# Weights turned inside the polar iterations, 15 fitted steps for 18, and routing one iteration later

## What was changed

The block of weight turns goes. Its loads and turns move into the front's block: `w_scan`, `w_up`, the router and two chunks of x are loaded first; the query and router weights are turned at once into one tile `qr_t` of 256+16 columns; the other 19 turns (`turn_weights`) stand in iteration 1. The SP queue loads the third chunk and the `down` weights behind the first `xn_ready`.

The polar iteration has 15 steps with fitted coefficients; the last chunk has no step beside it. In each iteration PE forms queries and logits in one matmul of 272 columns, half of them ahead of the last product and half behind it; the square overwrites the gram's bank and the last product the bank of `xt`. ACT copies the gram, forms `gram_b` from PSUM and copies all queries. DVE begins each iteration with the route of the chunk before; normalise stands behind the update of `w_scan`. The last route stands alone at the end. Removed lines are in the listing above; the diff shows the new ones, with the removed ones where they are short.

```diff
-LIFT, LIFTS = (3.4445, -4.7750, 2.0315), 14
-CLOSE, CLOSES = (15 / 8, -10 / 8, 3 / 8), 4
-ITERS = LIFTS + CLOSES
+LIFT, LIFTS = (4.0560942602719985, -11.003514790278913, 7.840340906616833), 11
+POLISH = ((4.834936905613692, -10.89576241427288, 7.354617442172868),
+          (1.9898154959026761, -1.3680815817191756, 0.3838586896754321),
+          (1.8764869426475037, -1.2525139926617186, 0.37602668746645845),
+          (15 / 8, -10 / 8, 3 / 8))
+ITERS = LIFTS + len(POLISH)
...
+        ps03, ps47 = (ctx.enter_context(nc.psum_tensor(n, [P, 4 * 512], F32)) for n in ("ps03", "ps47"))
+        ps = [t[:, b * 512:(b + 1) * 512] for t in (ps03, ps47) for b in range(4)]
...
+        GRAM, XT, TURN, Q = 0, 1, (2, 3), (4, 5, 6, 7)
+        def turns_of(m):
+            return [mat_n[:, m, o, k * P:(k + 1) * P] for k in range(KC) for o in range(KC)]
+        turns = [(flat(v_t), turns_of(1))]
...
+        TURNS_IN = 1
-            with eng.Fori(0, LIFTS) as i:
-                iteration(i, LIFT, True, True)
-            with eng.Fori(LIFTS, CHUNKS - 1) as i:
-                iteration(i, CLOSE, True, True)
-            iteration(CHUNKS - 1, CLOSE, True, False)
-            with eng.Fori(CHUNKS, ITERS) as i:
-                iteration(i, CLOSE, False, False)
-        assert LIFTS < CHUNKS - 1 and CHUNKS < ITERS
+            for i in range(TURNS_IN + 1):
+                iteration(i, LIFT, True)
+            with eng.Fori(TURNS_IN + 1, LIFTS) as i:
+                iteration(i, LIFT, True)
+            for i in range(LIFTS, ITERS):
+                iteration(i, POLISH[i - LIFTS], True)
+            iteration(CHUNKS - 1, None, False)
+        assert ITERS == CHUNKS - 1
...
+                sp.dma_start(w_scan[:, :, :], w_scan_raw.rearrange("(k p) c -> p k c", p=P)).then_inc(raw_loaded, 16)
+                sp.dma_start(mat_n[:, 0, :, :], w_up.rearrange("(o p) c -> p o c", p=P)).then_inc(first_loaded, 16)
+                sp.dma_start(router_n[:, :], router_w).then_inc(first_loaded, 16)
                 load_x(0)
-                load_next(0)
+                load_x(1, xb_second, x_second_loaded)
+                sp.dma_start(mat_n[:, 1, :, :], w_v.rearrange("(o p) c -> p o c", p=P)).then_inc(w_loaded, 16)
+                sp.dma_start(up_n[:, 0:N_SHARED, :], shared_up.rearrange("s e h -> e s h")).then_inc(w_loaded, 16)
+                sp.dma_start(up_n[:, N_SHARED:, :], routed_up.rearrange("r e h -> e r h")).then_inc(w_loaded, 16)
+                sp.wait_ge(xn_ready, 1)
+                load_x(2)
+                for k in range(KC):
+                    sp.dma_start(down_n[:, 0:N_SHARED, k, :],
+                                 shared_down[:, k * P:(k + 1) * P, :].rearrange("s h e -> h s e")).then_inc(w_loaded, 16)
+                    sp.dma_start(down_n[:, N_SHARED:, k, :],
+                                 routed_down[:, k * P:(k + 1) * P, :].rearrange("r h e -> h r e")).then_inc(w_loaded, 16)
+                for g in range(G):
+                    sp.dma_start(ident_rows[:, g * C:(g + 1) * C],
+                                 identity.rearrange("(a c) -> a c", a=1).broadcast_to([P, C])).then_inc(idr_loaded, 16)
+                store_q(0)
+                sp.wait_ge(idr_loaded, 16 * G)
                 pad(0)
-                with sp.Fori(1, CHUNKS - 1) as i:
+                pad(1)
+                with sp.Fori(2, CHUNKS - 1) as i:
...
             def _(pool):
+                pool.memset(ones[:, :], 1.0).then_inc(const_ready, 1)
...
+                def queries(i, h):
+                    for t in range(2 * h, 2 * h + 2):
+                        for k in range(KC):
+                            mm = pe.matmul(ps[Q[t]][:, 0:C + N_ROUTED], xn_t[:, k, t * P:(t + 1) * P], qr_t[:, k, :],
+                                           start=(k == 0), stop=(k == KC - 1))
+                    mm.then_inc(q_ready[h], 1)
+                def turn_gates(i):
+                    pe.wait_ge(gate_ready, i + 1)
+                    for t in range(G):
+                        mm = pe.transpose(ps[TURN[1]][0:N_ROUTED, t * P:(t + 1) * P], gate[:, t, :], ident[:, :])
+                    mm.then_inc(gate_turned, 1)
+                def turn_weights():
+                    for h in range(2):
+                        pe.wait_ge(q_copied[h], TURNS_IN)
+                    pe.wait_ge(w_loaded, 16 * N_WLOADS)
+                    for n, (_, sources) in enumerate(turns):
+                        if n >= len(Q):
+                            pe.wait_ge(turn_copied[n % 2], (n - len(Q)) // 2 + 1)
+                        for j, s in enumerate(sources):
+                            mm = pe.transpose(ps[Q[n % len(Q)]][:, j * P:(j + 1) * P], s, ident[:, :])
+                        mm.then_inc(turned, 1)
+                    pe.wait_ge(turn_copied[0], (len(turns) + 1) // 2)
+                    pe.wait_ge(turn_copied[1], len(turns) // 2)
+                def iteration(i, _, polar):
+                    static = isinstance(i, int)
+                    if polar:
+                        pe.wait_ge(polar_x, i + 1)
+                        square_product(GRAM, w_scan, w_scan).then_inc(gram_ready, 1)
+                        for k in range(KC):
+                            for o in range(KC):
+                                mm = pe.transpose(ps[XT][:, k * C + o * P:k * C + (o + 1) * P],
+                                                  w_scan[:, o, k * P:(k + 1) * P], ident[:, :])
+                        mm.then_inc(xt_turned, 1)
+                    pe.wait_ge(xn_ready, i + 1)
+                    pe.wait_ge(gate_copied, i + 1)
                     for k in range(KC):
                         for t in range(G):
+                            mm = pe.transpose(ps[TURN[k]][:, t * P:(t + 1) * P], xn[:, t, k * P:(k + 1) * P], ident[:, :])
+                    mm.then_inc(xn_turned, 1)
+                    if polar:
+                        pe.wait_ge(gram_copied, i + 1)
+                        pe.wait_ge(poly_tmp, i + 1)
+                        square_product(GRAM, gram, gram).then_inc(gram2_ready, 1)
+                    pe.wait_ge(xn_copied_act, i + 1)
+                    pe.wait_ge(xn_copied_dve, i + 1)
+                    if not static or i > 0:
+                        turn_gates(i - 1)
+                        for h in range(2):
+                            pe.wait_ge(q_copied[h], i)
+                    if static and i == 0:
+                        pe.wait_ge(q_t_copied, 1)
+                        pe.wait_ge(router_copied, 1)
+                    if static and i == TURNS_IN:
+                        turn_weights()
+                    queries(i, 0)
+                    if polar:
+                        pe.wait_ge(xt_copied, i + 1)
+                        pe.wait_ge(poly_ready, i + 1)
+                        square_product(XT, xt, poly).then_inc(xb_ready, 1)
+                    queries(i, 1)
+                pe.wait_ge(const_ready, N_CONST + 1)
+                pe.wait_ge(first_loaded, 2 * 16)
+                for j, s in enumerate(turns_of(0)):
+                    mm = pe.transpose(ps[Q[0]][:, j * P:(j + 1) * P], s, ident[:, :])
+                mm.then_inc(first_turned, 1)
+                for k in range(KC):
+                    mm = pe.transpose(ps[Q[1]][:, k * N_ROUTED:(k + 1) * N_ROUTED], router_n[:, k * P:(k + 1) * P],
+                                      ident[0:N_ROUTED, 0:N_ROUTED])
+                mm.then_inc(first_turned, 1)
+                pe.wait_ge(sq_ready, 1)
+                pe.matmul(ps[GRAM][:, 0:1], ones[:, :], ss[:, :], start=True, stop=True).then_inc(ss_ready, 1)
                 iterations(pe, iteration)
...
+            def copy_turns(eng, copy, which):
+                for n, (dest, _) in enumerate(turns):
+                    if n % 2 == which:
+                        eng.wait_ge(turned, n + 1)
+                        copy(dest, ps[Q[n % len(Q)]][:, :]).then_inc(turn_copied[which], 1)
             @block.scalar
             def _(act):
                 act.sem_inc(xnt_stored, 16)
                 act.sem_inc(gate_stored, 16)
+                act.sem_inc(gate_copied, 2)
+                def copy_queries(i, h):
+                    act.wait_ge(q_ready[h], i + 1)
+                    nc.scalar.copy(X[:, bass.ds(i * G + 2 * h, 2), :],
+                                   ps47[:, :].rearrange("p (t c) -> p t c", t=G)[:, 2 * h:2 * h + 2, 0:C]).then_inc(q_copied[h], 1)
+                def exponentials(i):
+                    act.wait_ge(router_step, ROUTER_STEPS * i + 2)
+                    nc.scalar.activation(exps[:, :, :], shifted[:, :, :], ACT.Exp).then_inc(r_exp, 1)
+                def copy_gates(i):
+                    act.wait_ge(gate_stored, 16 * i + 16)
+                    act.wait_ge(gate_turned, i + 1)
+                    nc.scalar.copy(gate_t[:, :], ps[TURN[1]][0:N_ROUTED, :]).then_inc(gate_copied, 1)
+                    act.wait_ge(gate_copied, i + 3)
```

(118 more changed lines are left out.)

183 lines of the change are left out of this document (38 added, 145 removed).

## The computation

```python
xn = _layernorm(x, axis=-1)                      # x: (2, 4096, 256)
U, _, Vt = jnp.linalg.svd(W_scan_raw, full_matrices=False)
W = U @ Vt                                       # polar factor of a 256 x 256 matrix
q = xn @ W_up.T; v = xn @ W_v.T
q = _pscan2(q, W, identity)                      # 12 doubling steps over the sequence
Y = q * v @ W_proj.T
probs = softmax(xn @ router_w.T); gate = the 4 largest of 16, the rest zero
ffn = sum over 2 shared and 16 gated routed experts of gelu(xn @ up.T) @ down.T
out = x + Y + ffn
```

## Baseline

| | us |
|---|---|
| median of 3 runs (3124.7 to 3133.63) | 3125.02 |
| the profiled execution, its own time | 3125.64 |
| its span, first to last instruction | 3123.8 |
| PE waits for the weights until | 21.93 |
| first polar product at | 36.32 |
| first instruction of the scan's block at | 274.19 |
| busy in the span: PE, DVE, ACT, POOL | 2725.4, 2875.8, 2742.7, 1928.1 |

### Its profile

How to read it: one execution, slowest core, us unless ns; L and a number is a source line. 1 busy time by engine, 2 the same in 40 slices (tenths; PEclk the granted TensorE clock), 3 DMA queues, 4 the chain that set the end, 5 groups by cost and what they waited for, 6 DMA issues and landing times. The chain is left out here.

```text
span 3123.8 us, 58140 instructions
## 1 busy us (share of the span) xinstructions
PE 2725.4 (87%) x11920; PEld 2089.5 (67%) x11920; DVE 2875.8 (92%) x3609; ACT 2742.7 (88%) x15215; POOL 1928.1 (62%) x813
## 2 busy tenths in 40 slices
PE   6996898989898889989898989888998989898967
PEld 5885676766666666667676666666666666666656
DVE  4776999999999999999999999999999999999932
ACT  1222999999999999999999999999999999999951
POOL 0002667667676767676666666676766666666643
PEclk9998999999999999999999999999999999999989
DMA  5554334334343434343434344433434343434326
GB/s 159 157 154 108 92 95 129 101 115 115 108 122 106 123 96 127 90 132 97 126 101 117 112 113 117 112 118 101 122 95 128 98 128 99 122 108 120 97 95 239
DMA packets 129329, 366.56 MB, mean 117 GB/s; under 512 B 19761, under 2 KB 24129, under 8 KB 129089
## 3 DMA queue, kind: packets, MB, share of 16 engines
q1 hardware_dynamic: 123968, 347.17, 39.0%
q10 hardware_dynamic: 5120, 17.30, 1.4%
HBM read 216.02 MB, written 148.37 MB: 117 GB/s over the span
## 5 line engine op out<-in xcount | busy, mean ns | idle before, releaser
L692 POOL TENSOR_TENSOR r_rms<-ms,neg_half 128x16 f32<-128x16 f32 x192 | 654.8, 3411 | 418.7 <-ACT z_sq L886 418.7
L893 ACT ACTIVATE z<-z,r_rms 128x64 f32<-128x64 f32 x3072 | 753.1, 339 | 6.0 <-POOL r_rms L692 6.0
L886 ACT ACTIVATE z_sq<-z 128x65 bf16<-128x65 f32 x3072 | 741.3, 256 | 0.0
L782 PE MATMUL ps<-w_scan,both_t 128*128 128x256 f32 x3072 | 697.9, 380 | 0.7 <-ACT both_t L858 0.7
L1014 DVE TENSOR_TENSOR prod<-ps,s_exp 128x1536 f32<-128x1536 f32 x384 | 657.0, 1752 | 12.5 <-PE ps L782 6.5
L782 PEld LDWEIGHTS ps<-w_scan,both_t 128*128 128x128 f32 x3072 | 587.2, 191 | 82.0 <-ACT both_t L858 1.1
L886 ACT ACTIVATION_READ_ACCUMULATOR z_sq<-z 128x1 f32 x3072 | 611.1, 199 | 0.0
L804 PE MATMUL ps<-exp_xt,up_t 128*128 128x512 f32 x1152 | 549.8, 620 | 23.1 <-ACT exp_x L900 21.8
L866 ACT ACTIVATE prod_act<-prod_act 128x64 f32<-128x64 f32 x2304 | 553.1, 248 | 13.3 <-DVE prod_act L947 13.3
L701 POOL TENSOR_TENSOR both<-left,X 128x1024 f32<-128x1024 f32 x192 | 453.0, 2359 | 132.6 <-issue 81.8
L817 PE MATMUL ps<-down_t,hidden 128*128 128x256 f32 x2304 | 523.4, 379 | 0.0
(11 more groups left out here) (115 smaller groups left out, 3295.1 us busy)
## 6 DMA issues: line engine op xcount, KB each, us to landing
state<-X SPq DMA_DIRECT2D x404, 256.0 KB, 3.2
left<-state SPq DMA_DIRECT2D x384, 256.0 KB, 3.8
gate_all<-gate_dram SPq DMA_DIRECT2D x256, 256.0 KB, 4.2
xb<-in_L_attn_x_dram SPq DMA_DIRECT2D x16, 512.0 KB, 3.5
state<-ident_rows SPq DMA_DIRECT2D x16, 512.0 KB, 4.2
xnt_dram<-xn_t ACTq DMA_DIRECT2D x16, 512.0 KB, 3.6
exp_xt<-xnt_dram SPq DMA_DIRECT2D x16, 512.0 KB, 4.4
v_dram<-exp_x SPq DMA_DIRECT2D x16, 512.0 KB, 4.5
```

Source lines behind the costliest of these rows:

```text
L692: pool.tensor_tensor(r_rms[u % 2][:, :], ms[u % 2][:, :], neg_half[:, :], ALU.pow).then_inc(rms_ready, 1)
L782: mm = pe.matmul(ps[V_BANKS[t // 2]][:, (t % 2) * C:(t % 2 + 1) * C], both_t[u % 3][:, k, t * P:(t + 1) * P], w_scan[:, k, :], start=(k == ...
L886: ins = nc.scalar.activation(z_sq[:, j, :], z[u % 2][:, j, :], ACT.Square, scale=(1 + j % LANES) * HD ** -0.5, accum_out=ms[u % 2][:, j:j ...
L893: ins = nc.scalar.activation(z[u % 2][:, j, 0:HD], z[u % 2][:, j, 0:HD], ACT.Copy, scale=r_rms[u % 2][:, j:j + 1])
```

## Expected

PE was taken as nearly full, its one wait being for DVE's route. Front 183.5 plus tail 19.4 put the scan's block at 202.9 us instead of 274.19; 3125.6 - 71.3 = 3054 us, range 3043 to 3071.

## Measured

Faster: a run takes 2.2% less time than it did.

The changed kernel takes 3057.91 us (median of 4 runs, 3056.52 to 3064.39), the kernel before 3125.95 on the same chip: a ratio of 0.978, 95% interval 0.977 to 0.980. Five later runs gave 3058.61 beside 3127.57, the same ratio. Predicted were 3054 us.

A forecast was written before the change was run, and what follows sets the result against it.

The forecast's parts named there:

- Start: Front's first loads and transposes: first gram at 8.4 us, where it was 36.32.
- Iteration 0: First polar iteration: statistics, normalise, turns, products and queries; last product issued by 18.9, next gram at 20.7 us.
- Weights: Iteration 1: loads there at 28.4 us, PE waiting 1.9 us, nineteen turns until 37.7, gram of iteration 2 at 42.9.
- Rival A: Weight turns in iteration 1: loads 4 us later and half clock for most turns, 3064 us; chance 0.13.
- Steady iterations: Polar loop through DVE's update, normalise, route and copy: period 10.95 us, PE's own work 10.28, PE waiting 0.7.
- Rival B: Steady iterations: ACT becomes the second bound, cover of 0.4 us gone, 1.25 us more per iteration, 3069 us; chance 0.13.
- sign of being wrong: Steady iterations: the prediction called itself wrong if PE waits for ACT's reads of the gram; cover put at 0.4 us.
- Fewer steps: Front's end: two iterations behind the last chunk go, 8.39 us each; gram 14 at 174.3, its last product issued at 183.5.
- Tail: Last chunk's routing, after everything else, up to the scan's block: 19.4 us, bounds 18 to 22.
- The scan's own length: Time behind the scan block's start: 2,850 us as before; a change in it was a sign of being wrong.
- Rival C: Steady iterations: stops let PE's clock fall to half throughout, 125 us more, 3179 us; chance 0.02.
- Rival D: Whole kernel: the scan starts early but ends when it ended, 3125 us; chance 0.02.

The follow-up runs named there:

- The rerun: The changed kernel measured once more, with nothing changed: 3058.61 us (3057.38 to 3062.65), scan's block at 204.19 us.
- the 16 steps: The kernel before with only the number of steps changed, 16 iterations instead of 18: 3112.65 us against 3126.7.
- the filled run: Against the kernel with the routing in its own iteration: 14 unread matmuls (two passes each) added behind PE's last product; 3146.53 us, and 3102.84 with 7.

## Looking back

### Why the prediction came out as it did

The mechanism held in the steady iterations; the start came out right with some luck, and the tail was wrong. The miss is 3.9 us against the profiled execution (3058.17 for 3054.3): -0.5 up to gram 14, 2.4 in the tail, 2.0 in the scan. By the steps of the prediction, with grams timed from their weight loads, some 0.2 us ahead of the products in the rows:

- *Start*: first gram 8.33 for 8.4. *Iteration 0*: the next gram at 21.84 for 20.7, since `xn` came 0.5 later, its turn behind a wait of 0.58 took 1.4 us, not 0.88, and the products 1.73, not 1.62.
- *Weights*: wrong in its wait. I had 1.9 us of waiting for loads; PE waited for none. Half of that comes from the loads: the last weights landed at about 27.5 us, not 28.4. I had reckoned with 289 GB/s, the mean of a rate that varies (340 to 358 from 6 to 12 us, 274 to 306 from 12 to 20 in the kernel before); here it was 341 from 8.33 to 21.84. The other half is luck: PE itself was done with the gates at 27.6 us, not 26.5. Turning was 9.33 for 9.3. Gram 2 came at 42.20 for 42.9. Rival A did not occur.
- *Steady iterations*: 10.98 for 10.95, by the loop I gave; its small misses cancel (last product 1.74 for 1.62, gates and half the queries 2.08 for 2.22). But two sizes behind it were off: PE's own work is 10.62, not 10.28 (I took a product from weight load to weight load, 1.62), so that PE has 0.37 us to spare and not 0.7; and the cover of ScalarE's reads is 0.20, not 0.4. Rival B was nearer than I thought: PE does wait for ACT's reads of the gram, which I had named as a sign of being wrong, 0.17 us an iteration; the period hides it, as PE has time to spare.
- *Fewer steps*: gram 14 at 173.81 for 174.3. The two bare iterations are worth 11.8 us alone, not 17; the rest is in the tail, which my sum paid for.
- *Tail*: the step that failed. It put the last queries at 3.56 us, full clock, behind PE's long wait for the route. They took 5.76, as the gram behind 3.10 us of waiting had taken 3.68, a row that I had used for the weights alone; with the stop cut to 0.93 us they took 3.51. So the clock was not 1.00 from iteration 2 on, as I had said: the mean in the tail was 0.75. From gram 14 to the block 31.0 us for 28.6.
- *The scan's own length*: 2851.6 for 2850, profiled 2.0 above before. The rerun gave 2851.4 (3055.6 - 204.19). But with the same scan the experiments lie between 2848.4 (the 16 steps) and 2856.7 (the filled run). Whether 2 us belong to the change stays open.
- *Rival C*, the slow clock, did not come about: the stops are 0.2 us. It needs a longer stop: with the routing in its own iteration it came, 36.7 us of it at the block (286.45 against 249.75 with the stop filled), and that kernel was slower than the one before. The Trainium skill, "TensorE: Matmul & The Clock Gate", section "HAM oscillation — how this bites in real kernels", says that a loop in which PE waits long in each turn loses the clock in each turn. The run with the routing in its own iteration agrees from its fifth iteration on (a mean clock of 0.80), though its third kept the clock at 1.00 behind the same stop; the filled one shows the reverse (1.00).
- *Rival D* falls: 69.4 us of lead at the block became 67.5 in the time.

### What to carry to other kernels

Price what follows a long wait of PE at the clock that the trace shows behind such a wait, in every place where the change makes one, the tail included; here some 3 us of standing cost nearly as much again behind it, in most places. Where two loops (PE's own work and a chain through another engine) are within a few per cent of each other, shortening one gains only the distance to the other: take PE's durations from matmul start to matmul start. A step that seems to end alone may cover a store or a route; look at what it hid before counting it as won.

### What the runs showed of the hardware

In the run with the routing in its own iteration, the 8 passes of a gram behind a stop of 3.15 us took 3.57 us instead of 1.73, in every iteration from the fifth on but not in the third, where they took 1.83 at a clock of 1.00; filling the stop with 14 passes made the kernel 37.6 us faster. Behind a stop of 3.85 us 16 query passes took 5.76 us, behind one of 0.93 us 3.51; stops of 0.2 us in each iteration left the clock at 1.00. Nor is the first work behind a long stop always slow: in the tail of the changed kernel the last four gate turns took 0.61 us behind 4.29 us of standing, as long as in a steady iteration (0.60). With loads alone the DMA engines moved 340 to 358 GB/s between 6 and 12 us and 274 to 306 between 12 and 20 in the kernel before; in the changed one, with loads and the first store under way, 341 from 8.33 to 21.84 us. No run shows what makes the difference.
